# Reordering the issue of four engines in a fused quantised attention product and a vector-pool lookup

### Which function is being tuned?

```python
def _fp8_quant_dequant(x):                     # scale by the whole tensor's maximum
    scale = 448.0 / jnp.maximum(jnp.max(jnp.abs(x)), 1e-12)
    q = jnp.clip(x * scale, -448.0, 448.0).astype(jnp.float8_e4m3fn)
    return q.astype(jnp.float32) / scale

def reference(x, ctx, mask, gate_w, gate_b, pool):   # x, ctx: 4 x 512 x 512; gate_w: 1251 x 512; pool: 1250 x 33 x 512
    x = x + jnp.einsum('bmk,bkn->bmn', fp8(layernorm(x)), fp8(ctx)) + mask
    y = layernorm(x)
    idx = jnp.argmax(jnp.einsum('bsh,vh->bsv', y, gate_w) + gate_b, axis=-1)
    x = x + jnp.where(idx == 1250, y, pool[min(idx, 1249), 16])
    return x
```

### What was edited?

SyncE issues the transpose of a tile's split row ahead of that of the unit's quantised rows. GpSimd's step makes coefficients, the sum of tile n-2 and the gather, where it made coefficients, gather, quantisation and the sum of tile n-1; ahead of the loop, unit 6 is quantised before tile 2's coefficients. Unit 5 (ctx rows 4 and 5) gets its magic number from ScalarE's magnitudes and one VectorE operation, where VectorE made it in two from the exponent bits. In step 0 VectorE takes unit 7 (x rows of tiles 4 and 5) and tile 3's moments ahead of the scan of tile 0's scores, and tile 2's remainder ahead of unit 8. TensorE gets eight filler matmuls (`keep_busy`) ahead of tile 0's product.

```diff
--- before.py
+++ after.py
@@ -229,7 +229,7 @@
                  ("w", 12, 2), ("x", 12, 2), ("w", 14, 2), ("x", 14, 2)]
         NFIRST = 8
         X0_UNIT, X1_UNIT, DVE_UNITS = 0, 3, 3
-        BY_EXPONENT = (0, 1, 5)
+        BY_EXPONENT = (0, 1)
         X23_UNIT = 4
         PE_QX = 2
         PE_Z2 = 3
@@ -341,10 +341,10 @@
 
             def step(n, b, j):
                 u = n + NFIRST
+                if ahead(n, 3):
+                    transpose_z2(n + 3)
                 if u < len(UNITS) and UNITS[u][0] == "x":
                     transpose_qx(u)
-                if ahead(n, 3):
-                    transpose_z2(n + 3)
                 if n:
                     store(n - 1)
 
@@ -492,8 +492,8 @@
             quantise(X23_UNIT)
             coefficients2(1, 1)
             quantise(5)
+            quantise(6)
             coefficients2(2, 0)
-            quantise(6)
             wait_landed(7)
             quantise(7)
 
@@ -510,18 +510,18 @@
                 pool.tensor_tensor(x_sb[:, n, :], x_sb[:, n, :], z2[:, n % ZR, :], ALU.add).then_inc(sum_done, 1)
 
             def step(n, b, j):
+                if ahead(n, 3):
+                    coefficients2(n + 3, (j + 3) % 2)
+                if n >= 2:
+                    add_gathered(n - 2, (n - 2) // TB, (n - 2) % TB)
                 if last_tile(n):
                     add_gathered(n - 1, (n - 1) // TB, (n - 1) % TB)
-                if ahead(n, 3):
-                    coefficients2(n + 3, (j + 3) % 2)
                 gather(n, b, j)
                 u = n + NFIRST
                 if u < len(UNITS):
                     if UNITS[u][0] == "x":
                         wait_landed(u)
                     quantise(u)
-                if 1 <= n < NT - 1:
-                    add_gathered(n - 1, (n - 1) // TB, (n - 1) % TB)
 
             steps(step)
 
@@ -645,6 +645,7 @@
             layernorm2(0, 0, 0)
             leading(0, 0)
             copy_qxT(1)
+            magnitudes(5)
             values("w", 4, 2)
             magnitudes(6)
             values("w", 6, 2)
@@ -906,7 +907,7 @@
             gate_rest(3)
             rest(0, 0)
             row_moments(1)
-            exponents(5)
+            magics(5)
             shifts(5)
             magics(6)
             shifts(6)
@@ -924,25 +925,26 @@
                     dve.tensor_tensor_reduce(sums[:, 0:head], scores[par][:, 0:head], gb[:, 0:head], 1.0, LEAST, ALU.add, ALU.max,
                                              head_top[:, :]).then_inc(head_top_done, 1)
                     dve.wait_ge(head_top_done, 1)
+                if n == 0:
+                    magics(7)
+                    shifts(7)
+                    row_moments(3)
                 dve.wait_ge(scores_done, n + 1)
                 dve.tensor_tensor_reduce(sums[:, head:], scores[par][:, head:G], gb[:, head:], 1.0,
                                          head_top[:, 0:1] if head else LEAST, ALU.add, ALU.max,
                                          top8[:, par, 0:1]).then_inc(top_done, 1)
-                if n == 0:
-                    magics(7)
-                    shifts(7)
-                if ahead(n, 3):
+                if n and ahead(n, 3):
                     row_moments(n + 3)
                 dve.wait_ge(top_done, n + 1)
                 dve.max_index(idx8[:, par, :], top8[:, par, :], sums[:, :]).then_inc(idx_done, 1)
                 dve.wait_ge(idx_done, n + 1)
                 dve.tensor_scalar(pool_row[:, n:n + 1], idx8[:, par, 0:1], float(L), float(LAYER),
                                   ALU.mult, ALU.add).then_inc(row_done, 1)
+                if n == 0:
+                    rest(2, 0)
                 if u < len(UNITS):
                     magics(u)
                     shifts(u)
-                if n == 0:
-                    rest(2, 0)
                 if ahead(n, 3):
                     rest_rows(n + 3, 1 - par)
                 if last_tile(n):
@@ -1030,6 +1032,7 @@
             pe.wait_ge(gate_scaled_done, 1)
             for i in range(NC):
                 gate_transposes(2, i)
+            keep_busy(trans, 8)
             product(0, 0, 0)
             pe.wait_ge(wlo_done, 1)
             for i in range(NC):
```

### Where does the old version spend its time?

How to read it: one execution, slowest core, us unless ns; L and a number is a source line. 1 busy time by engine, 2 the same in 40 slices (tenths; PEclk the granted TensorE clock), 3 DMA queues, 4 the chain that set the end, 5 groups by cost and what they waited for, 6 DMA issues and landing times.

```text
span 187.6 us, 2264 instructions
## 1 busy us (share of the span) xinstructions
PE 135.8 (72%) x739; PEld 75.9 (40%) x739; DVE 149.2 (80%) x236; ACT 90.5 (48%) x124; POOL 118.6 (63%) x137
## 2 busy tenths in 40 slices
PE   0000031775979795999899799996999999999900
PEld 0000030653836362455354454553545555455500
DVE  1878899999969996998799699899695785774541
ACT  2079861999794553580761844745404404300000
POOL 3397880634988568379869959879865445334440
PEclk9999999999699998799999999999999999999995
DMA  5999999289962003313813756339237362463133
GB/s 204 339 390 388 386 386 364 90 148 189 207 115 56 0 0 80 92 53 75 207 56 89 194 121 160 108 79 207 85 84 189 89 171 59 108 169 113 45 133 107
DMA packets 32522, 28.78 MB, mean 153 GB/s; under 512 B 22171, under 2 KB 22427, under 8 KB 32510
## 3 DMA queue, kind: packets, MB, share of 16 engines
q1 hardware_dynamic: 29646, 21.30, 39.1%
q0 software_dynamic: 2864, 7.34, 17.0%
HBM read 19.19 MB, written 4.19 MB: 125 GB/s over the span
## 4 chain that ended last, share of the span: by engine, by line
DVE 28%; PE 26%; POOL 13%; issue 11%; DMA 9%; ACT 9%; SPq 2%; POOLq 0%; DVEq 0%; ACTq 0%
PE scores L987 7%; PE scores L989 7%; PE scores L988 7%; DMA x_sb<-in_x 5%; DVE idx L937 4%; DVE sums L928 4%; POOL qx L397 3%; DVE ctx_sb L717 3%; POOL z L503 3%; DMA z2T<-gate_sb 2%; PE prod L967 2%; DVE cmax L772 2%; DVE x_sb L726 2%; ACT qw L593 2%; DVE mv_stats L734 2%
## 5 line engine op out<-in xcount | busy, mean ns | idle before, releaser
L987 PE MATMUL scores<-whi,z2T 128*128 128x512 f16 (+1 forms) x192 | 65.9, 343 | 3.8 <-DMA z2T<-gate_sb 3.3
L988 PE MATMUL scores<-wlo,z2T 128*128 128x512 f16 (+1 forms) x192 | 66.0, 344 | 0.0
L989 PE MATMUL scores<-whi,z2T 128*128 128x512 f16 (+1 forms) x192 | 65.9, 343 | 0.0
L563 ACT ACTIVATE trans<-x_sb,small 128x512 f32<-128x512 f32 x13 | 10.2, 782 | 50.3 <-POOL small L452 46.4
L503 POOL DMA_INDIRECT z<-in_L_ffn_vector_pool,pool_row x16 | 21.6, 1351 | 18.8 <-DVE pool_row L939 16.8
L997 PE MATMUL scores<-ident,gate_sb 128*128 128x128 f32 (+1 forms) x40 | 8.4, 381 | 28.3 <-DMA gate_sb<-in_L_ffn_gate_w 26.5
L928 DVE CUSTOM_DVE_ANT_0 sums<-scores,gb 128x1251 f32<-128x1251 f32 x15 | 21.8, 1456 | 7.9 <-PE scores L989 7.9
L987 PEld LDWEIGHTS scores<-whi,z2T 128*128 128x128 f16 x192 | 18.8, 98 | 22.4 <-DMA z2T<-gate_sb 4.8
L988 PEld LDWEIGHTS scores<-wlo,z2T 128*128 128x128 f16 x192 | 18.8, 98 | 16.6 <-issue 0.8
L989 PEld LDWEIGHTS scores<-whi,z2T 128*128 128x128 f16 x192 | 18.8, 98 | 15.7 <-issue 0.7
L937 DVE FIND_INDEX8 idx<-top,sums 128x8 uint32<-128x1251 f32 x16 | 23.3, 1455 | 0.0
(11 more groups left out here) (95 smaller groups left out, 213.0 us busy)
## 6 DMA issues: line engine op xcount, KB each, us to landing
ctx_sb<-in_ctx SPq DMA_DIRECT2D x4, 1024.0 KB, 14.8
out<-x_sb SPq DMA_DIRECT2D x15, 256.0 KB, 2.3
x_sb<-in_mask_Bx1xS_ff POOLq DMA_DIRECT2D x3, 1024.0 KB, 14.5
x_sb<-in_x SPq DMA_DIRECT2D x4, 512.0 KB, 5.2
x_sb<-in_x SPq DMA_DIRECT2D x2, 1024.0 KB, 10.2
gate_sb<-in_L_ffn_gate_w SPq DMA_DIRECT2D x2, 1024.0 KB, 14.5
gb<-in_L_ffn_gate_b SPq DMA_DIRECT2D x1, 625.5 KB, 11.9
mask_sb<-in_mask_Bx1xS_ff SPq DMA_DIRECT2D x1, 256.0 KB, 11.7
```

What stands on the lines that cost most here:

```text
L987: pe.matmul(dst, z2lo[:, par, k, :], whi[:, k, lo:hi], start=k == 0, stop=False)
L988: pe.matmul(dst, z2hi[:, par, k, :], wlo[:, k, lo:hi], start=False, stop=False)
L989: last = pe.matmul(dst, z2hi[:, par, k, :], whi[:, k, lo:hi], start=False, stop=k == KT - 1)
```

### What were the times without the change?

| | |
|---|---|
| time, median of 3 runs | 189.92 us (189.24 to 190.31) |
| time of the profiled execution | 189.42 us |
| its span | 187.6 us |
| TensorE busy (matmul) | 135.8 us, 72% |
| VectorE busy | 149.2 us, 80% |
| GpSimd busy | 118.6 us, 63% |
| ScalarE busy | 90.5 us, 48% |
| chain that ended last | VectorE 28%, TensorE 26%, GpSimd 13%, issue 11% |
| granted TensorE clock under 0.9 of full speed after the head | slices 10 (0.6), 15 (0.8) and 16 (0.7) of 40, counted from 0; a slice is 4.69 us |
| GpSimd waits for VectorE's row index (L503) | 16.8 us in 11 waits |
| GpSimd waits for VectorE's moments (L446) | 16.3 us in 9 waits |

### What was predicted before the run?

The prediction took TensorE, at 7.24 us a tile, to bound the kernel's end. Its terms 2.1 (gap), 3.5 (tile loop) and 0.4 (unit 5, fillers) summed to 6.0 us, giving 183.9 us, range 181.0 to 187.6.

### Did it help?

Faster: a run takes 4.2% less time than it did.

The kernel after takes 181.84 us (median; 181.50 to 182.58) against 190.12 us for the kernel before in the same comparison: a ratio of 0.9575, 95% interval 0.9537 to 0.9613. The profiled execution took 181.99 us, with a span of 180.2 us against 187.6.

The account below looks back on a forecast made before the run.

Parts of the forecast that it names:

- Bound and floor: End of the kernel: TensorE runs without a gap from 130 us on, products 7.24 us apart, the floor of a tile.
- a shorter tile loop: Tile loop: with the 1.27 us sum behind the coefficients, 7.03 us a tile instead of 7.66; 3.5 us taken.
- The gap ahead of tile 4's product: TensorE's 2.13 us wait before tile 4: x4's magic and shift ahead of the scan, tile 2's rest earlier, about -2.1 us.
- a share of 0.4 us: Unit 5's saved VectorE pass, at the price of a ScalarE pass, and the filler matmuls: -0.4 us together.
- The lower clock: Behind the gap at tile 4: part of the 5.6 us, 0.8 and 0.7 in two slices, should go with the gap.
- The 5.6: Products of tile 4 to tile 12: 63.5 us where the floor gives 57.9, so 5.6 us can be won.
- The way to slower: Tile loop: sum delays gather and quantise 1.27 us in about three double steps, +3.8 against -2.1, 191.6 us; slower 0.05.

### Why was the prediction right in the time and wrong in a main step?

The forecast was 183.9 us in a range of 181.0 to 187.6; 181.84 was measured, 8.3 us faster than before where 6.0 were forecast. Bound and floor were read rightly: TensorE ends the kernel, its floor is 7.23 us a tile, and the kernel after runs at that floor from the product of tile 4 on. That the time fell into the range is in part luck: 3.5 of the 6.0 us were put on a shorter tile loop, which did not come, and a move that had no term brought about as much.

**The main cause.** From the product of tile 0 on the kernel after is 8.0 us shorter, in two parts. The first, 3.1 to 3.4 us, is the order of SyncE's queue. Before, a tile's split row (which its scores need), ready in VectorE's step, waited in the queue behind the quantised rows of a unit that GpSimd had not finished; for tile 6 it was issued 5.6 us after it was ready, and TensorE waited three times for such rows, 3.3 us in all. With this order put back alone in the kernel after, 3.4 us came back; with it alone in the kernel before, 3.1 us were won, and the waits were gone. Most of the rest, 4.2 us, is the start of the loop: x4, the quantised rows of tile 4, are made earlier, so that tile 4's product stands 2.5 us earlier behind that of tile 0, and with the 2.13 us gap ahead of this product goes the lower clock behind it, another 1.7 us.

**The gap ahead of tile 4's product.** The prediction put 2.1 us on it, 2.5 were measured. But it gave the credit to VectorE's order in step 0, which takes x4's unit ahead of the scan of tile 0's scores. With that order put back alone in the kernel after, tile 4's product stood as early as after (25.5 us behind tile 0's): in both traces GpSimd's pass over x4 starts 20.3 us behind tile 0's product, with no wait for VectorE ahead of it. About 1.0 us was lost behind that product. What brings x4 forward stands ahead of the loop, in unit 5 and unit 6. Added to SyncE's order alone (28.3 us to tile 4's product), unit 5's saved VectorE pass gave 26.3 and unit 6's earlier pass on GpSimd 26.4; with both, and the rest of the change except step 0's order, it was 25.5. The prediction gave unit 5 a share of 0.4 us, together with the filler matmuls, and unit 6's move had no term. Two things no run shows: what step 0's order does in the kernel before, where GpSimd did wait 1.72 us for VectorE's shift of x4, and what the filler matmuls do alone.

**The lower clock.** That it would go with the gap was right. Before, TensorE's granted clock was 0.83 from 70 to 80 us, behind an idle 2.13 us; at first it ran near its lower level of 1.2 GHz (0.55 from 73.8 to 77.5 us), then at 2.4 GHz again. In the kernel after, without idle time there, it was 1.00. The two runs that added unit 5's or unit 6's move to SyncE's order agree: where TensorE's weight loads had stood idle for 2.31 us (2.36 before) the clock was 0.83, where they had for 1.00 us it stayed at 1.00.

**The tile loop: the step that failed.** The prediction held that moving GpSimd's sum (the gathered row added to x) out of the chain from gather to coefficients would cut a tile from 7.66 to 7.03 us, and took 3.5 us for it, the clock's share included. The loop of VectorE and GpSimd kept 7.66 us a tile. Before, VectorE waited 1.67 us in every second step for the coefficients, through ScalarE; after, it waits for nothing in steps 1 to 8, but from step 2 on GpSimd's sum runs beside VectorE's magic operation (which makes the rounding number of the next unit), and that takes 1.29 us instead of 0.42 in every step. With the sum put back alone it took 0.42 us again, the eight tiles from the product of tile 4 to that of tile 12 took 57.9 us, as with the sum moved, and the time was 0.9611 of the kernel before against 0.9575, with intervals that overlap. The Trainium skill, in "GPSIMD Engine Reference", section "Key points", says that GpSimd shares its SBUF interfaces with VectorE and contends with VectorE's two-port modes and instructions with two SBUF inputs; the trace agrees in that VectorE's operation takes 1.29 us beside the sum and 0.42 without it, but it does not show in which mode the operation ran.

**What was missing.** SyncE's move, the largest single part, had no term in the sum at all. The eight tiles gave back all the 5.5 us that they had above the floor, where 3.5 of 5.6 had been taken, but through the queue and the clock, not through a shorter loop. (The 5.6 is 0.16 us too large: it starts at the timeline's record of a product and ends at the chain's.)

**Why TensorE can run at 7.23 us beside a loop of 7.66.** The split rows have a lead, and the units end before it is used up. In the kernel after the row of tile 5 is issued 6.5 us before TensorE begins that tile (86.86 against 93.35), and that of tile 10 only 4.4 us before (125.14 against 129.51): 0.42 us less with every tile. From step 9 on there is no unit left and VectorE is quicker (6.5 us a step). With SyncE's order put back the lead is smaller by the wait for the quantised rows, and TensorE waited again, 2.8 us in four waits.

**The way to slower** in the prediction, the gather held up by the sum for 3.8 us in all, did not come. The gather does start right behind the sum, but 1.1 us after VectorE's row index in each step, where before it started 0.8 and 1.9 us after it in turn; GpSimd's wait for the row index fell from 16.8 to 8.1 us in all, and no gather is in the chain that ended last while the loop runs.

### What carries over to other kernels?

In an issuing queue that serves two consumers, put the request that is ready first and needed first ahead; a wait for the other one's data holds everything behind it, and the trace shows this as a transpose issued microseconds after its producer ended (5.6 us here). When an operation of GpSimd or VectorE is moved off a chain, look at what it will run beside on the other of the two: the wait may come back as a longer instruction (0.42 us became 1.29). Give every moved line of a change its own term in the sum, even where its engine is nearly idle.

### What did the runs show of the hardware?

While one of VectorE and GpSimd runs an operation over two SBUF tensors, the other can be held until it ends. VectorE's shift, 1.23 us elsewhere, took 3.18 us when it began with a GpSimd pass of 2.12 us: both began within 0.03 us of each other, and the shift ended 1.09 us after the pass, about its own length later. In the kernel before:

```profile
58.17 2.12 POOL L397 TENSOR_TENSOR qw<-ctx_sb,magic 128x1024 bf16<-128x1024 f32 x1
...
58.20 3.18 DVE L717 TENSOR_TENSOR ctx_sb<-ctx_sb,magic 128x1024 f32<-128x1024 f32 x1
```

It goes the other way as well: GpSimd's power of one element a partition, 0.55 to 0.57 us elsewhere, took 1.55 us beside VectorE's shift in the kernel after, and ended 0.4 us behind it.

```profile
56.26 1.55 POOL L450 TENSOR_TENSOR small<-small,minus_half 128x1 f32<-128x1 f32 x1
...
56.16 1.23 DVE L718 TENSOR_TENSOR ctx_sb<-ctx_sb,magic 128x1024 f32<-128x1024 f32 x1
```
